# Three experts' second layers computed whole, and half of the combine broadcasts issued from ScalarE's queue

### What does this kernel compute?

```python
logits = einsum('th,eh->te', x, router_w)          # H = 128, E = 8
topk_logits, topk_idx = top_k(logits, 2)
combine = zeros((T, E)).at[arange(T)[:, None], topk_idx].add(softmax(topk_logits))
hmid = gelu(einsum('th,efh->etf', x, w1) + b1)     # F = 256
y = einsum('etf,ehf->eth', hmid, w2) + b2
out = einsum('eth,te->th', y, combine)
x = x + out
```

### What does the change do?

Experts 0, 6 and 7 no longer have upper and lower parts in the second layer: their gelu is computed once, and the product is a float32 matmul with the unsplit `w2_sb`. For experts 6 and 7 the hidden values are multiplied by the combine weight first, and both second layers are summed in one PSUM accumulation, in two halves of tokens, behind expert 5; their biases are joined to the weighted output of expert 3. The lower parts of chunks (2,1) and (3,1) go from GpSimd to VectorE. GpSimd splits w2 for experts 1 to 5 only. One norm2 goes from ScalarE to VectorE. The transpose of the combine weights moves behind the first chunk of expert 3's first layer. Four of the eight broadcasts are issued by ScalarE, behind the gelus of expert 1 and a wait for the store.

```diff
-    LO_ON_POOL = [(2, 1), (3, 1), (4, 1), (5, 1)]
+    LO_ON_POOL = [(4, 1), (5, 1)]
+    AHEAD_WEIGHED = [6, 7]
+    WHOLE = [0] + AHEAD_WEIGHED
+    SPLIT = [e for e in range(E) if e not in WHOLE]
+    BIAS_JOINS = {6: 3, 7: 3}
+    W2_PARTS = [(1, 2), (2, 4), (4, 6)]
...
-        y_ps = [bank[b] for b in (4, 7, 4, 7, 4, 7, 6, 3, 1)]
+        y_ps = [bank[b] for b in (7, 4, 7, 4, 7, 4, 1)]
+        sum_ps = [bank[6], bank[3]]
...
-        LOADS = [0, 1, 2, LAST, 3, 4, 5, 6]
+        LOADS, LOADS_BY_ACT = [0, 2, 6, 4], [1, 3, 7, 5]
...
+        def spread_weights(eng, e):
+            rows = combine_dram[e * OWN:(e + 1) * OWN, :].rearrange("(o j) p -> o (j p)", o=1)
+            eng.dma_start(combine_all[:, e, :], rows.broadcast_to([P, HW])).then_inc(comb_in[e], 16)
... GpSimd
-            split_w2(3)
...
-            lo(2, 1)
-            lo(3, 1)
             add(0)
             lo(4, 1)
             add(1)
             lo(5, 1)
-            for e in range(2, E - 2):
+            for e in range(2, 6):
                 add(e)
... ScalarE
-            act.wait_ge(s["rstd2_done"], 2)
-            norm2(3)
...
             def gelu0(h):
                 act.wait_ge(s["h_done"], h + 1)
                 for c in range(FC):
-                    bias = smalls_sb[:, B1 + c:B1 + c + 1]
-                    upper = A.activation(hidden_hi[:, 0, c, cols(2 * h, 2)], h0_ps[h][c], ACT.Gelu, bias=bias)
-                    whole = A.activation(h0_ps[h][c], h0_ps[h][c], ACT.Gelu, bias=bias)
-                upper.then_inc(s["hi_done"], 1)
-                whole.then_inc(s["gelu_done"], 1)
+                    last = A.activation(hidden_whole[:, 0, c, cols(2 * h, 2)], h0_ps[h][c], ACT.Gelu, bias=bias1(0, c))
+                last.then_inc(s["gelu_done"], 1)
...
+            def gelu_in_place(i, c):
+                act.wait_ge(s["h_done"], i * FC + c + 1)
+                h = h_ps[i % 3][c][:, :]
+                A.activation(h, h, ACT.Gelu, bias=bias1(i, c)).then_inc(s["gelu_done"], 1)
...
             gelu0(1)
-            for i, c in chunks[FC:-FC]:
+            gelu(1, 0)
+            gelu(1, 1)
+            act.wait_ge(s["comb_stored"], 16)
+            for e in LOADS_BY_ACT:
+                spread_weights(act, e)
+            for i, c in split_chunks[FC:]:
                 gelu(i, c)
-            for c in range(FC):
-                act.wait_ge(s["hidden_weighed"], c + 1)
-                copy(hidden_hi[:, LAST, c, :], h_ps[LAST % 3][c][:, :]).then_inc(s["hi_done"], 1)
+            for i in AHEAD_WEIGHED:
+                for c in range(FC):
+                    gelu_in_place(i, c)
... VectorE
             norm2(2)
+            norm2(3)
...
-            lo0(0)
             dve.wait_ge(s["x1T_done"], 2)
             V.tensor_tensor(acc[:, :], x1T_ps[:, :], x_boT[:, :], ALU.add).then_inc(s["added"], 1)
-            lo0(1)
             lo(1, 0)
             lo(1, 1)
             lo(2, 0)
+            lo(2, 1)
             lo(3, 0)
             weigh(0)
+            lo(3, 1)
             lo(4, 0)
             weigh(1)
             lo(5, 0)
             weigh(2)
-            last_bias()
-            lo(6, 0)
+            weigh_hidden(6, 0)
+            weigh_hidden(6, 1)
             weigh(3)
-            lo(6, 1)
-            weigh_hidden(0)
-            weigh_hidden(1)
+            join_bias(6)
+            join_bias(7)
+            weigh_hidden(7, 0)
+            weigh_hidden(7, 1)
             weigh(4)
-            lo(LAST, 0)
             weigh(5)
-            lo(LAST, 1)
-            weigh(6)
-            dve.wait_ge(s["weighed"], LAST)
-            dve.wait_ge(s["added"], LAST)
-            V.tensor_tensor(acc[:, :], acc[:, :], weighted_y[:, LAST - 1, :], ALU.add).then_inc(s["added"], 1)
             finish(0)
             finish(1)
... TensorE
+                    if (i, c) == (3, 0):
+                        pe.wait_ge(s["combine_done"], 1)
+                        T.transpose(combT_ps, combine[:, :, :].rearrange("p e j -> p (e j)"), ident[:, :]).then_inc(s["combT_ps_done"], 1)
+            def whole_output():
+                pe.wait_ge(s["combT_done"], 1)
+                pe.wait_ge(s["w2_in"], 16)
+                pe.wait_ge(s["gelu_done"], 2)
+                for c in range(FC):
+                    last = T.matmul(y_ps[0][:, :], w2_sb[:, chunk(0, c)], hidden_whole[:, 0, c, :], start=(c == 0), stop=(c == FC - 1))
+                last.then_inc(s["y_done"], 1)
+            def summed_output(i, h):
+                t = cols(2 * h, 2)
+                for c in range(FC):
+                    pe.wait_ge(s["hidden_weighed"], AHEAD_WEIGHED.index(i) * FC + c + 1)
+                    last = T.matmul(sum_ps[h][:, t], w2_sb[:, chunk(i, c)], hidden_whole[:, WHOLE.index(i), c, t],
+                                    start=(i == AHEAD_WEIGHED[0] and c == 0), stop=(i == LAST and c == FC - 1))
...
-            for n in range(E - AHEAD, len(OUTPUTS)):
-                output_products(n)
+            for i in WEIGHED_AFTER[E - AHEAD:]:
+                split_output(i)
+            for i in AHEAD_WEIGHED:
+                summed_output(i, 0)
+                summed_output(i, 1)
```

More of the change, by code:

```diff
@@ L43, in attention_moe_program @@
     AHEAD = 3
-    COMBINE_AT = 2
     W_PARTS = 4
     WARM = 6
-    LO_ON_POOL = [(2, 1), (3, 1), (4, 1), (5, 1)]
+    LO_ON_POOL = [(4, 1), (5, 1)]
     WX = P + E
+    AHEAD_WEIGHED = [6, 7]
[3 more added lines that the diff above has]
+    W2_PARTS = [(1, 2), (2, 4), (4, 6)]
     with ExitStack() as ctx:
@@ L128, in attention_moe_program @@
         hidden = sb("hidden", [P, len(LO_ON_POOL), HW])
-        hidden_hi = sb("hidden_hi", [P, E, FC, HW], F32R)
-        hidden_lo = sb("hidden_lo", [P, E, FC, HW], F32R)
+        hidden_whole = sb("hidden_whole", [P, len(WHOLE), FC, HW])
+        hidden_hi = sb("hidden_hi", [P, len(SPLIT), FC, HW], F32R)
+        hidden_lo = sb("hidden_lo", [P, len(SPLIT), FC, HW], F32R)
         combine_all = sb("combine_all", [P, E, HW])
-        weighted_y = sb("weighted_y", [P, E - 1, HW])
+        weighted_y = sb("weighted_y", [P, E - len(AHEAD_WEIGHED), HW])
         acc = sb("acc", [P, HW])
@@ L159, in attention_moe_program @@
         LAST = E - 1
-        OUTPUTS = [(e, slice(0, HW)) for e in range(E - 1)]
-        OUTPUTS += [(E - 1, slice(h * HW // 2, (h + 1) * HW // 2)) for h in range(2)]
-        y_ps = [bank[b] for b in (4, 7, 4, 7, 4, 7, 6, 3, 1)]
+        WEIGHED_AFTER = [e for e in range(E) if e not in AHEAD_WEIGHED]
+        y_ps = [bank[b] for b in (7, 4, 7, 4, 7, 4, 1)]
+        sum_ps = [bank[6], bank[3]]
         NAMES = """x_own_in x_other_in wk_in w_attn_in small_in w1_in w2_in
@@ L174, in attention_moe_program @@
             w1_lo_done w2_lo_done
-            h_done gelu_done hi_done hidden_weighed lo_dve lo_pool y_done weighed bias_base added  halves_first halves_second out_stored""".split()
+            h_done gelu_done hi_done hidden_weighed lo_dve lo_pool y_done weighed sum_done added  halves_first halves_second out_stored""".split()
         s = {n: sem(n) for n in NAMES}
         w1_hi_done = [sem(f"w1_hi_done{n}") for n in range(W_PARTS)]
-        w2_hi_done = [sem(f"w2_hi_done{n}") for n in range(W_PARTS)]
+        w2_hi_done = [sem(f"w2_hi_done{n}") for n in range(len(W2_PARTS))]
         comb_in = [sem(f"comb_in{e}") for e in range(E)]
+        bias_base = {e: sem(f"bias_base{e}") for e in set(BIAS_JOINS.values())}
         pairs = [range(OWN // 2), range(OWN // 2, OWN)]
@@ L185, in attention_moe_program, with part2 @@
         EXPERTS_PER_PART = E // W_PARTS
-        chunks = [(i, c) for i in range(E) for c in range(FC)]
-        LOADS = [0, 1, 2, LAST, 3, 4, 5, 6]
+        EXPERT = FC * P
+        split_chunks = [(i, c) for i in SPLIT for c in range(FC)]
+        LOADS, LOADS_BY_ACT = [0, 2, 6, 4], [1, 3, 7, 5]
         def part(n):
             return slice(n * WP, (n + 1) * WP)
+        def part2(n):
+            return slice(W2_PARTS[n][0] * EXPERT, W2_PARTS[n][1] * EXPERT)
         def cols(j, n=1):
@@ L198, in nth @@
         def nth(i, c, on_pool):
-            return sum(((k in LO_ON_POOL) == on_pool) for k in chunks if k <= (i, c))
+            return sum(((k in LO_ON_POOL) == on_pool) for k in split_chunks if k <= (i, c))
         def wait_lo(eng, i, c):
@@ L228, in _ @@
             for e in LOADS:
-                rows = combine_dram[e * OWN:(e + 1) * OWN, :].rearrange("(o j) p -> o (j p)", o=1)
-                sp.dma_start(combine_all[:, e, :], rows.broadcast_to([P, HW])).then_inc(comb_in[e], 16)
+                spread_weights(sp, e)
             for h, summed in enumerate(("halves_first", "halves_second")):
@@ L285, in _, with lower_weights @@
             g.tensor_scalar(x_boT[:, :], xT_sb[:, 0:HW], wk_sb[:, D:D + 1], None, ALU.add).then_inc(s["x_boT_done"], 1)
[L287 to L290, removed]
+            def lower_weights(whole, hi, lo, hi_done, lo_done, t):
+                pool.wait_ge(hi_done, 1)
```

(135 more changed lines are left out.)

### Where does the old version spend its time?

One profiled execution on the slowest core, in us unless ns is written; L12 is line 12 of the kernel. 1 busy time (PEld: TensorE's weight loads), 2 busy tenths in 40 slices (PEclk: granted clock), 3 DMA queues, 4 the chain that ended last, 5 costly groups with the idle time before them and its releaser, 6 DMA issues.

```text
span 48.8 us, 796 instructions; the slowest of 8 cores (47.9 to 48.8 us)
## 1 busy us (share of the span) xinstructions
PE 41.8 (86%) x235; PEld 35.0 (72%) x235; DVE 31.2 (64%) x109; ACT 32.1 (66%) x71; POOL 35.1 (72%) x47
## 2 busy tenths in 40 slices
PE   1999948999999997899974899999999999999100
PEld 1899835999888865599953378887888788889000
DVE  2309906576045666849959973374659999997910
ACT  3600719482546787799999999999999997400000
POOL 1820069999999999999999702839999998887000
PEclk9999999999999999999999999999999999999999
DMA  0496799999500000000000027347589000000032
GB/s 0 111 330 63 167 262 309 289 362 315 228 0 0 13 0 0 0 0 7 0 0 13 0 69 188 138 97 275 211 319 386 35 0 13 0 0 0 7 123 91
DMA packets 2501, 5.40 MB, mean 111 GB/s; under 512 B 288, under 2 KB 960, under 8 KB 2240
## 3 DMA queue, kind: packets, MB, share of 16 engines
q1 hardware_dynamic: 2496, 5.34, 35.4%
HBM read 5.06 MB, written 0.28 MB: 109 GB/s over the span
## 4 chain that ended last, share of the span: by engine, by line
ACT 37%; PE 24%; DMA 10%; DVE 9%; issue 5%; POOLq 3%; POOL 3%; SPq 2%; DVEq 1%
ACT hidden_hi L421 13%; DMA wk_sb<-wkT 10%; ACT bank L423 8%; ACT hidden L423 5%; PE bank L715 4%; PE bank L722 4%; ACT hidden_hi L430 3%; ACT bank L431 3%; DVE weighted_y L625 3%; POOLq L51 3%; POOL acc L319 3%; DVE bank L605 2%; PE bank L758 2%; PE bank L763 2%; PE bank L755 2%
## 5 line engine op out<-in xcount | busy, mean ns | idle before, releaser
L289 POOL TENSOR_TENSOR w_lo<-w_sb,w_hi 128x512 fp32r<-128x512 f32 x8 | 10.2, 1276 | 0.6
L421 ACT ACTIVATE hidden_hi<-bank,smalls_sb 128x512 fp32r<-128x512 f32 x12 | 9.6, 796 | 0.0
L618 DVE TENSOR_TENSOR hidden_lo<-bank,hidden_hi 128x512 fp32r<-128x512 f32 x10 | 6.8, 683 | 4.0 <-ACT bank L423 3.9
L809 PE MATMUL bank<-xn_hi,w_hi 128*128 128x256 f32 (+1 forms) x22 | 7.7, 352 | 1.3 <-DVE hidden_lo L610 1.2
L313 POOL TENSOR_TENSOR hidden_lo<-hidden,hidden_hi 128x512 fp32r<-128x512 f32 x4 | 5.6, 1407 | 3.5 <-ACT hidden L423 3.5
L319 POOL TENSOR_TENSOR acc<-acc,weighted_y 128x512 f32<-128x512 f32 x6 | 7.8, 1295 | 0.4
L810 PE MATMUL bank<-xn_hi,w_lo 128*128 128x256 f32 (+1 forms) x22 | 7.3, 333 | 0.0
L813 PE MATMUL bank<-xn_lo,w_hi 128*128 128x256 f32 (+1 forms) x22 | 7.2, 333 | 0.0
L839 PE MATMUL bank<-hidden_hi,w_hi 128*128 128x512 f32 (+1 forms) x18 | 6.6, 371 | 0.0
L840 PE MATMUL bank<-hidden_hi,w_lo 128*128 128x512 f32 (+1 forms) x18 | 6.6, 370 | 0.0
L809 PEld LDWEIGHTS bank<-xn_hi,w_hi 128*128 128x128 f32 x22 | 4.1, 188 | 2.9 <-DVE hidden_lo L610 1.9
(11 more groups left out here) (126 smaller groups left out, 89.3 us busy)
## 6 DMA issues: line engine op xcount, KB each, us to landing
combine_all<-combine_dram SPq DMA_DIRECT2D x8, 256.0 KB, 7.3
w_sb<-w1T SPq DMA_DIRECT2D x1, 1024.0 KB, 8.3
w_sb<-w2T SPq DMA_DIRECT2D x1, 1024.0 KB, 10.3
x_sb<-x_tok SPq DMA_DIRECT2D x2, 256.0 KB, 3.0
out<-acc SPq DMA_DIRECT2D x2, 128.0 KB, 1.8
w_attn_sb<-w_attn SPq DMA_DIRECT2D x1, 192.0 KB, 5.1
smalls_sb<-smalls SPq DMA_DIRECT2D x1, 80.0 KB, 5.3
wk_sb<-wkT SPq DMA_DIRECT2D x1, 64.5 KB, 5.0
```

Source lines behind the costliest of these rows:

```text
L289: g.tensor_tensor(lo[:, part(n)], whole[:, part(n)], hi[:, part(n)].bitcast(F32), ALU.subtract)\
L421: A.activation(hidden_hi[:, i, c, :], h, ACT.Gelu, bias=bias).then_inc(s["hi_done"], 1)
L618: V.tensor_tensor(hidden_lo[:, i, c, :], h_ps[i % 3][c][:, :], hidden_hi[:, i, c, :].bitcast(F32), ALU.subtract)\
L809: T.matmul(dst, w1_hi[:, chunk(i, c)], xn2_hi[:, t], start=True, stop=False)
```

### How fast was the old version?

| | |
|---|---|
| median of 2 runs | 50.91 us (50.27 to 51.56) |
| profiled execution, its own time | 50.54 us |
| its span, slowest core | 48.8 us (cores 47.9 to 48.8) |
| granted TensorE clock | 0.989 to 1.000 of full speed |
| busy share PE / DVE / ACT / POOL | 86% / 64% / 66% / 72% |
| fp32r matmul, 128x512, hidden and output products (14 + 14 + 14 of the second layer) | 396 to 398 ns each record |
| fp32r matmul, 128x256 (L813) | 281 ns each record, one per product |
| float32 matmul, 128x256 (L787) | 380 ns each record, two per product |
| fp32r lower part on VectorE, 128x512 (L618) | 683 ns x10 |
| the last VectorE piece (L639) | starts 45.91, 0.61 us |

### What was predicted before the run?

ScalarE's gelus, then VectorE's queue and GpSimd's last adds, were to bound the kernel: +0.6 us on ScalarE and 8.3 us behind it ended at 48.2 us against 46.5, +1.6, of which 1.4 kept: 52.3 us, range 50.5 to 53.3.

### What happened to the run time?

Slower: a run takes 5.8% more time than it did.

| | before | after |
|---|---|---|
| median | 50.96 us (10 runs) | 53.43 us (11 runs, 53.06 to 53.74) |
| ratio to before, 95% interval | | 1.058 [1.053, 1.063] |
| profiled execution, its time and span | 50.54 us, 48.8 us | 53.34 us, 51.3 us |
| busy PE / DVE / ACT / POOL, us | 41.8 / 31.2 / 32.1 / 35.1 | 42.6 / 29.5 / 28.1 / 29.5 |

Medians are over all runs, while the ratios leave out those that came out some per cent long, mostly with a lower granted clock on one die, and compare with the kernel before as it was timed alongside, so that a ratio is not the quotient of two medians given here. The change made the kernel slower by 5.8%. ScalarE, VectorE and GpSimd all do less work than before, and the kernel takes longer. These are lines of the page after (busy tenths in 40 slices, DMA queues, busy groups).

What follows compares the result with a forecast made beforehand.

Steps and rivals of the forecast that it cites:

- ScalarE gains 0.7 us ahead of expert 1 and 1.1 us on expert 6: ScalarE's gelus: dropped second passes end work before expert 1 about 0.7 us earlier; expert 6 loses two of 0.56 us.
- ScalarE stands 0.7 us for the store and 1.7 us for four issues, together 2.4 us: ScalarE's stream: reached at 27.0 us, it waits 0.7 to 0.8 us for the store, then issues four broadcasts at 429 ns.
- the net on ScalarE: Expert 6's second gelu: -0.7 - 1.1 + 0.7 + 1.7 = +0.6 us, at about 39.9 us instead of 39.3.
- VectorE's and GpSimd's queue behind expert 6's second gelu lasts 8.3 us: Kernel's end: VectorE's operations some 4.6 us, GpSimd's last two adds 1.3 us each, two finishing adds; ends at 48.2 us.
- TensorE does not set the end: TensorE's stream: loses a 0.97 us wait, whole products cost somewhat more, finishes near 44.6 us, before the end.
- Of the sum of +1.6 us, 1.4 are kept, since waits may overlap: Whole kernel: end at 48.2 us against 46.5 before gives +1.6 us, cut to 1.4 for possibly overlapping waits.
- With issues of 0.1 us TensorE becomes the limit, and the time is about 50.6 us: Alternative for ScalarE's issues: at 0.1 us each ScalarE gains 1.3 us, TensorE limits, about 50.6 us, no slower than before.

### Why was the prediction wrong?

The prediction said slower, 52.3 us with a range of 50.5 to 53.3; measured were 53.43 us. The way was right, and so was the mechanism, a stand of ScalarE for DMA issues in its own stream; of 2.5 us it forecast 1.4. The step that failed most is the size of that stand, put at 2.4 us, which was 2.94 us. The other 0.6 us are 0.3 us of the queue behind the last gelus, and 0.3 us taken off or lost in adding up.

The main cause of the measured outcome is the four DMA issues, and the wait for the store ahead of them, in ScalarE's own stream: they hold up the gelus of experts 2 to 7 by 2.94 us. With all eight broadcasts given back to SyncE, and the whole second layers kept, the kernel took 51.17 us (1.011 of before instead of 1.058). With four issues and the wait put alone on the kernel before, it took 52.37 us (1.034 [1.021, 1.048] of before). The rest are two smaller moves of the change: with SyncE issuing and the transpose of the combine weights back in its early place the kernel took 50.58 us, as long as before, and with the last add moved from GpSimd back to VectorE as well 49.83 us, 1.5% less than before. So the three placements cost 7.3 points, and what is left of the change was a gain of 1.5%: the whole second layers of experts 0, 6 and 7, with two lower parts and a norm2 moved to VectorE. No run separates the whole second layers from these moves.

The steps of the prediction, one by one:

- *ScalarE gains 0.7 us ahead of expert 1 and 1.1 us on expert 6.* Right: the first gelu of expert 1 started at 24.74 us instead of 25.40, and experts 6 and 7 took one pass a chunk, 0.57 us apart.
- *ScalarE stands 0.7 us for the store and 1.7 us for four issues, together 2.4 us.* This is the step that failed: the term was mis-sized, by 0.5 us. The stand was 2.94 us: 0.85 us of waiting, 2.04 us of issuing, and 0.05 us to the next gelu. The 1.7 us was four times the median of 429 ns; one record of the four took 665 ns, and small gaps lie between. With it the net on ScalarE was +1.1 us, not +0.6: expert 6's second gelu ended at 40.45 us instead of 39.36.
- *VectorE's and GpSimd's queue behind expert 6's second gelu lasts 8.3 us.* Close: it lasted 8.6 us, against 7.2 us before. VectorE's part was 5.0 us and not 4.6, among other things since the two biases took 1.6 us together and not 1.4. That the last add had gone from VectorE to GpSimd lay in this term, but the prediction did not price it as a loss of its own: with it moved back to VectorE alone, the kernel took 52.76 us, 0.67 us less.
- *TensorE does not set the end.* Right: its last product was done at 47.07 us, and the finishing add waited for GpSimd until 48.28. Its own end was forecast at 44.6 us, though; it lost 1.7 us to waits on lower parts of the late gelus and on expert 0's weighted output, which VectorE's queue held behind them. With the gelus on time, in the kernel of 49.83 us, it was done at 44.47 us.
- *Of the sum of +1.6 us, 1.4 are kept, since waits may overlap.* This step had no row behind it, and it failed too, by 0.2 us; the sum itself is 0.1 us short, as 48.2 less 46.5 is 1.7. Nothing overlapped on that path: 1.1 us on ScalarE and 1.4 us in the queue behind it are the whole 2.5 us. The profiled spans differ by 2.5 us, and the measured times by 2.5 us in their medians and 5.8% in the ratio.
- *With issues of 0.1 us TensorE becomes the limit, and the time is about 50.6 us.* This does not follow from the prediction's own terms: 1.3 us less puts expert 6's second gelu at 38.6 us, and 8.3 us behind it is 46.9, later than TensorE's 44.6 and 0.4 us later than before, about 51.3 us. With no issue on ScalarE at all the kernel took 51.17 us, and GpSimd's adds still released the last additions.

It was also open in the prediction whether ScalarE's stand was cheaper than SyncE's record of an issue suggests. It is not: 363, 456 and 665 ns are the shortest, the median and the longest of its four issues, beside 339, 433 and 680 of SyncE's in the same execution. The Trainium skill (*Perfetto Trace Analysis*, "DMA Instruction — HWDGE") says that the reported record of such a DMA instruction ends where the sequencer becomes free for the next one, and does not hold the movement of the data. The trace agrees: the gelu behind the four issues started 0.05 us after their end, while the broadcasts landed a median of 7.6 us after they were issued.

Why the store came later: the transpose that feeds it went behind three products of expert 3. The store was issued at 26.45 us instead of 25.70, though ScalarE's gelus were ahead of their old times. That is three products, 0.23 us apart, ahead of a 0.3 us transpose for which the store was waiting. In the early place TensorE had no wait for it, as the combine weights were ready 0.2 us before TensorE got there: with the transpose alone put back, the kernel took 52.47 us.

What the second queue bought: eight issues were over in 2.0 us instead of the 4.10 to 4.87 us that SyncE took for them by itself. It did not pay here, since ScalarE's gelus stood behind the issues, and VectorE and TensorE waited for the gelus. The Trainium skill (*DMA: Bandwidth & Descriptors*, issuing engines are not separate DMA queues) says that starting DMAs from several engines at once only saves the time of initiating them, "which is usually small relative to the DMA itself". The trace agrees for one broadcast (0.45 us beside 7 us). Yet the 2.0 us of initiating four of them on a loaded engine was the largest part of the loss.

It was not tried whether the four issues cost less at another place in ScalarE's stream, nor was the order on VectorE behind the last gelus changed (output 3 weighed ahead of expert 6's hidden values). One row points to a gain from the first: with the four issues put on the kernel before, the store was done as a gelu had just started, the first issue ran beside that gelu, and ScalarE stood 1.80 us for 2.31 us of issuing. How much each would give is open.

### What carries over to other kernels?

An issue of a DMA in a compute engine's stream is work of that engine, and it is priced by the record and not by the bytes; before moving issues to a second queue, see whether the engine that owns it is on the path, and whether the data's first user waits for the landing at all. A change of several moves is best priced move by move: here the idea, with the few moves that were not told apart from it, was worth -1.5%, and the placements around it +4.7, +1.2 and +1.4 points. And a sum of terms that lie in ordered queues is not to be shaved by a guess of overlap.

### What did the runs show of the hardware?

- Two queues issued side by side without slowing each other: four broadcasts each on SyncE's and ScalarE's queue took 2.01 and 2.04 us at the same time (1.90 to 2.31 us over the runs), where one queue needed 4.10 to 4.87 us for eight.
- An issue in ScalarE's stream can start while the activation ahead of it still runs: a gelu started at 27.20 us with a record of 0.70 us, and the issue behind it at 27.22 us. The gelu behind the four issues started 0.04 us after the last of them.
- A float32 matmul of 128x512 has two records here, 0.43 us apart (four in 1.72 us for expert 0's two chunks), so 0.86 us a chunk, where three fp32r products take 0.70 us. Whole products are the dearer ones for TensorE, by 0.16 us a chunk; what they save is on the other engines (busy 32.1 to 28.1 us on ScalarE, 31.2 to 29.5 on VectorE, 35.1 to 29.5 on GpSimd).
